# The matrix engine's program written out in full, and the score mask in four 64x64 products

### Which function is being tuned?

```python
xn = rmsnorm(x, norm_w)
q, k, v = split(xn @ w_qkv)                  # 16 heads of 64
q, k = rope(q), rope(k)
# segments of 64 tokens, each with 16 learned keys and values
scores = einsum('bhid,bhjd->bhij', q_s, concat(pm_k, k_s)) * scale
allowed = (cols < PM) | (cols - PM <= rows)
scores = where(allowed, scores, finfo.min)
out = einsum('bhij,bhjd->bhid', softmax(scores), concat(pm_v, v_s)) @ w_out + b_out
x = layernorm(x + out)
gate = softmax(x @ gate_w + gate_b)
weights = gate * (gate >= 0.1); weights = weights / sum(weights)
y = sum(weights[:, e] * (x @ expert_w[e] + expert_b[e]) for e in range(8))
x = layernorm(x + y)
```

### What does the change do?

TensorE's call of `run` gives `first` as GROUPS - 1, so groups -1 to 6 are written out, no loop is made, and all of TensorE's g are plain numbers. The other engines keep their loops. The mask of a job is four products with 64 rows and 64 output partitions each, over the same 256 columns, where it was two with 128 and 128.

```diff
@@ run
-            with eng.Fori(first, GROUPS - 1) as g:
-                for u in range(JOBS):
-                    step(g, u)
+            if first < GROUPS - 1:
+                with eng.Fori(first, GROUPS - 1) as g:
+                    for u in range(JOBS):
+                        step(g, u)
@@ TensorE, step
-                    for b in range(2):
-                        mm(score[:, b, :, 0:SEG], identb_sb[:, :], mask_sb[:, :].rearrange("p (i k) -> p i k", k=SEG),
-                           start=True, stop=False, skip_group_check=True)
+                    for s in range(SEGS):
+                        for b in range(2):
+                            rows, cols = slice(SEG * b, SEG * b + SEG), slice(SEG * s, SEG * s + SEG)
+                            mm(score[cols, b, :, 0:SEG], identb_sb[rows, rows],
+                               mask_sb[rows, :].rearrange("p (i k) -> p i k", k=SEG), start=True, stop=False,
+                               skip_group_check=True)
@@ TensorE, behind step
-            run(pe, step)
+            run(pe, step, GROUPS - 1)
```

### Where does the old version spend its time?

One profiled execution on the slowest core, in us unless ns is written; L12 is line 12 of the kernel. 1 busy time (PEld: TensorE's weight loads), 2 busy tenths in 40 slices (PEclk: granted clock), 3 DMA queues, 4 the chain that ended last, 5 costly groups with the idle time before them and its releaser, 6 DMA issues.

```text
span 565.5 us, 17907 instructions
## 1 busy us (share of the span) xinstructions
PE 494.9 (88%) x6192; PEld 398.4 (70%) x6192; DVE 383.6 (68%) x950; ACT 372.1 (66%) x1635; POOL 358.8 (63%) x457
## 2 busy tenths in 40 slices
PE   1848988999999996999799997999889999988772
PEld 1525777778878885888587885788767888767651
DVE  4944687576768773787567784787747778745476
ACT  4367876878787773887567775777747777656310
POOL 2717664766786674877647773867748776745434
PEclk9979998999999997999989997999979999989986
DMA  7236433333243332332323333233323332320000
GB/s 209 67 99 160 110 81 76 94 100 81 68 104 100 82 86 68 78 103 71 91 67 81 94 94 84 61 100 75 86 76 77 100 85 72 86 58 10 12 1 28
DMA packets 104193, 46.36 MB, mean 82 GB/s; under 512 B 76496, under 2 KB 95440, under 8 KB 104112
## 3 DMA queue, kind: packets, MB, share of 16 engines
q1 hardware_dynamic: 104112, 45.19, 31.0%
HBM read 9.77 MB, written 2.10 MB: 21 GB/s over the span
## 4 chain that ended last, share of the span: by engine, by line
PE 62%; DVE 10%; POOL 9%; issue 8%; ACT 6%; DMA 3%; SPq 2%; POOLq 0%; DVEq 0%; ACTq 0%
PE ps_o L1034 8%; PE ps_p L1024 7%; PE ps_s L1065 7%; PE ps_t L1009 5%; PE ps_qk L964 5%; PE ps_qk L966 4%; PE ps_qk L965 4%; DVE prod L806 4%; ACT prob L570 3%; PE ps_s L1058 2%; PE ps_p L1021 2%; PE ps_qk L995 2%; POOL roped L485 2%; PE ps_v L952 2%; PE ps_v L950 2%
## 5 line engine op out<-in xcount | busy, mean ns | idle before, releaser
L479 POOL TENSOR_TENSOR roped<-prod 128x512 f32<-128x512 f32 x64 | 82.3, 1286 | 135.9 <-DVE prod L806 135.8
L806 DVE TENSOR_TENSOR prod<-ps_qk,angle 128x512 f32<-128x512 f32 x248 | 155.8, 680 | 13.7 <-PE ps_qk L966 13.2
L570 ACT ACTIVATE prob<-ps_s,neg_max 128x80 f32<-128x80 f32 x512 | 160.3, 355 | 4.2 <-DVE neg_max L828 4.2
L570 ACT ACTIVATION_READ_ACCUMULATOR prob<-ps_s,neg_max 128x1 f32 x512 | 120.6, 236 | 0.0
L585 ACT COPY values<-ps_v 64x256 f32<-64x256 f32 x256 | 93.9, 367 | 39.3 <-PE ps_v L952 36.2
L828 DVE TENSOR_REDUCE neg_max<-ps_s 128x8 f32<-128x640 f32 x64 | 52.5, 821 | 86.8 <-PE ps_s L1065 86.6
L518 ACT COPY probT_seg<-ps_t 128x512 f32<-128x512 f32 x64 | 37.5, 586 | 94.7 <-PE ps_v L1013 94.5
L421 POOL TENSOR_TENSOR prob_seg<-prob,rden 128x512 f32<-128x512 f32 x64 | 66.8, 1043 | 31.7 <-DVE rden L867 31.6
L485 POOL TENSOR_TENSOR roped<-prod 128x512 f32<-128x512 f32 x64 | 82.5, 1290 | 0.0
L1034 PE MATMUL ps_o<-probT_seg,values 64*64 64x64 f32 x2048 | 73.7, 221 | 0.1
L1034 PEld LDWEIGHTS ps_o<-probT_seg,values 64*64 64x64 f32 x2048 | 64.9, 135 | 8.0 <-issue 0.6
(11 more groups left out here) (116 smaller groups left out, 916.7 us busy)
## 6 DMA issues: line engine op xcount, KB each, us to landing
kT<-roped SPq DMA_DIRECT2D x256, 64.0 KB, 2.1
qT<-roped SPq DMA_DIRECT2D x252, 64.0 KB, 2.0
x_in<-in_x SPq DMA_DIRECT2D x8, 256.0 KB, 3.1
x_res<-in_x SPq DMA_DIRECT2D x8, 256.0 KB, 3.0
out_dram<-r_x SPq DMA_DIRECT2D x16, 128.0 KB, 1.9
angle<-in_cos SPq DMA_DIRECT2D x16, 64.0 KB, 2.6
angle<-in_sin SPq DMA_DIRECT2D x16, 64.0 KB, 2.6
qT<-in_wqk SPq DMA_DIRECT2D x2, 256.0 KB, 5.5
```

The source lines that it names most:

```text
L479: pool.tensor_tensor(roped[:, q, 0, :], prod[:, r, 0, :], prod[:, r, 1, :], ALU.subtract).then_inc(add_done[0], 1)
L570: last = nc.scalar.activation(prob[:, r, i, :], score[:, i % 2, i // 2, :], ACT.Exp, bias=neg_max[:, r, i:i + 1], accum_out=den[:, r, i:i ...
L806: last = nc.vector.tensor_tensor(prod[:, r, k, :].rearrange("p (t q) -> p t q", q=P), bank[:, part, :].rearrange("p (t q) -> p t q", q=P), ...
```

### How long did it take before?

| | |
|---|---|
| median of 3 runs | 565.97 us (565.62 to 567.32) |
| the profiled execution's own time | 567.33 us |
| its span in the profile | 565.5 us |
| mean granted clock of TensorE | 0.947 |
| TensorE busy with matmuls | 494.9 us (88%), 6192 matmuls |
| VectorE busy | 383.6 us (68%) |
| ScalarE busy | 372.1 us (66%) |
| GpSimd busy | 358.8 us (63%) |
| mask products, L1058 | 128, 25.9 us busy |
| chain of waits: share on TensorE / "issue" | 62% / 8% |

### What happened to the run time?

Change in run time: -5.7%.

| | before | after |
|---|---|---|
| median | 566.32 us (565.62 to 567.32) | 534.22 us (533.35 to 534.89) |
| ratio | | 0.9431, 95% interval 0.941 to 0.9452 |
| the profiled execution's own time, its span | 567.33 us, 565.5 us | 533.35 us, 531.5 us |
| mean granted clock of TensorE | 0.947 | 0.974 |
| TensorE busy | 494.9 us | 473.4 us |

The kernel is 32.1 us faster; 547 us was forecast, with a range from 537 to 558 us. The other engines do the same work in the same busy time.

A forecast was written before the change was run, and what follows sets the result against it. The prediction took TensorE to bound the middle of the kernel. It summed 566 - 25.7 (pauses and slow stretches) + 12 (other engines' pauses) - 5 (mask) = 547.3 us, and predicted 547 us, between 537 and 558 us.

The forecast's parts named there:

- TensorE bounds the middle of the kernel: Middle of the kernel: TensorE is busy 88% of the span, and the chain of waits lies on it for 62%.
- the pauses with the slow stretch behind them: TensorE's four jumps back: 16.2 us of issue pauses, about 9.5 us of slower running behind them, up to 25.7 us to win.
- If theirs are as long as TensorE's, 4 us: Jumps of ScalarE, VectorE, GpSimd: hidden pauses would show; slack absorbs 1 to 1.5 us, about 3 us a jump returns.
- The mask on four tiles: Mask of each of 64 jobs: products overlap, about 0.2 us instead of 0.31 us; 6 us, of which 5 counted.
- the give-back: Four jumps of the other engines' loops: their pauses return 12 us of the 25.7 us won.
- The prediction's own other terms: Whole kernel, from 566 us: 25.7 us won at TensorE's jumps and 5 us by the mask.

### Why was the prediction wrong: nothing came back?

The kernel went from 566.3 to 534.2 us, where 547 us was forecast.

The main cause of the gain: TensorE's loop stood so that its code was fetched anew in each pass. Each of its four jumps back cost two pauses, 4.1 us together, and about 2.5 us for a stretch behind them at a granted clock of 0.50 instead of 1.00. The program without a loop, with the old mask, took 540.2 us beside 564.7 us. What makes a jump dear is not the loop but the place of its code: with the loop kept and all of TensorE's code moved by 100 instructions the kernel took 544.9 us, though it spent 5.8 us more at its start, and its instruction transfers fell from 61 to 25. A three-pass loop, which cost nothing (538.1 us), got the pauses by a move of 120 instructions (563.5 us; of the 25.4 us more, 13.7 us lie at the two jumps and 10.2 us ahead of the ninth mask, mostly in the waits that made the move).

TensorE's code comes in transfers of 16 KB, 256 instructions, called pieces here. With the borders of the pieces laid where the second pauses stand, the loop's body touches 8 pieces in the two kernels that fetched it anew and 7 in the two that kept it. Whether that count decides, or how close ahead of a border the loop starts (24 and 40 instructions against 180 and 160), stays open, as all four bodies have the same length.

Point by point:

- TensorE bounds the middle of the kernel, and the pauses with the slow stretch behind them are on the path: right. Forecast were 25.7 us, measured with the loop alone removed 24.5 us. That the cost hung on the place of the code was not foreseen, and the forecast did not need it.
- "If theirs are as long as TensorE's, 4 us", the pauses of ScalarE, VectorE and GpSimd would show once TensorE's were gone and give back 3 us a jump, 12 us: this step failed. In the trace after the change VectorE and ScalarE idle 0.85 and 0.75 us at their jump, and TensorE's results end it; GpSimd idles 1.22 us, and VectorE's result ends it. With those three engines written out as well the kernel took 533.1 us, against 534.2 us with their loops. The prediction carried TensorE's pause over to engines for which no row showed one, and the trace of the kernel before showed that they had none: their branches last 0.04 to 0.07 us where TensorE's last 3.4 to 3.9 us, and from 240 to 475 us, with three jumps of each engine, none of their code was fetched, while TensorE's took 31 transfers. Their loop bodies are short, 261, 175 and 112 instructions against TensorE's 1641; that the length is why they stayed was not tried by itself.
- The mask on four tiles overlaps and saves 0.1 us a job, 5 us in all: right in kind, somewhat low. It takes 0.16 us off each job, 10 us over 64 jobs, of which 6 to 8 us arrive: 6.0 us lie between the medians with and without it (540.2 and 534.2 us), and 7.0 us between the traces. Part of the rest is that TensorE then waits more for GpSimd (9.5 instead of 7.3 us).
- The sum without the give-back is 566.3 - 24.5 - 6.0 = 535.8 us, beside 534.2 us measured; the kernel before was 1.6 us faster in the runs that gave the 24.5 us. The prediction's own other terms give 535.3 us without the give-back, which lies below its range: the range, from 537 us on, held some give-back for certain.

The Trainium skill, "Advanced Engine Details and Errata", section "ISA Cache", gives 128 KB for TensorE's instructions, in lines of 16 KB or 256 instructions. The transfers of 16,384 bytes and the two pauses 13 x 256 instructions apart agree with the size of a line. That a body over 7 pieces stayed and one over 8 did not would fit 128 KB if one piece ahead of the running one is fetched too, which no run shows by itself. The section also says "Only 2 cache lines!", and for TensorE the runs differ: 7 pieces stayed over five passes.

The Trainium skill, "Runtime: NRT & Kernel Launch", section "Instruction fetch mechanics", says that a taken branch to code outside of the current window of 2 pages stalls until the page is fetched, and names this as a reason to write loops out. The trace agrees where the body touches 8 pieces (4.1 us of pauses at a jump). Where it touches 7 it shows no such stall, though the jump goes back over more than two pieces, so here the measurement decides.

### What carries over to other kernels?

Where an engine waits for "issue" at each turn of a loop, look at the instruction queue before writing the loop out: if it moves the body again in every pass, the body does not stay on the chip. Then a body that starts elsewhere in the code can be worth nearly as much as no loop at all (544.9 us, of which some 5 us are the waits that made the move, against 540.2 us here); a shorter body was not tried. Do not assume such a pause in another engine's loop without a row of that engine, or a line of its instruction queue; and price a pause of TensorE with the slow clock behind it, here 2.5 us on top of 4.1 us.

### What did the runs show of the hardware?

- TensorE's instructions come in transfers of 16,384 bytes, 256 instructions. The kernel before, with 6,452 compiled instructions (25.2 pieces), made 61 of them; moved by 100 instructions it made 25. The difference is 9 for each of four jumps.
- A body of 1641 instructions (105 KB) stayed on the chip over five passes at one place and was refetched in every pass 100 instructions away.
- A refetch stopped TensorE twice, for 2.0 to 2.5 us before the first mask behind the jump and for 1.4 to 2.6 us some 24 or 40 instructions into the body; no wait for "issue" followed in the rest of the pass.
- ScalarE, VectorE and GpSimd, with bodies of 261, 175 and 112 instructions, fetched no code again at their jumps, and their branches lasted 0.04 to 0.07 us.
- Behind four mask products of 64x64 on four tiles the scores start after 0.13 us, where two of 128x128 over the same columns needed 0.33 us; but the first of the four starts 0.33 us behind the 128x128 projection ahead of it, where the 128x128 mask started after 0.23 us.
